# Attention pairs and feed-forward blocks in one program, with tiles of h turned between other work and the output weights loaded in pair 6

### Which function is being tuned?

```python
# x: (4, 4096, 1024) f32, 16 heads of 64
x = x + attn(layernorm(x), Wq, bq, Wk, bk, Wv, bv, Wo, bo)   # rope, softmax, out @ Wo.T + bo
h0 = layernorm(x)
h = h0
for blk in range(3):
    y = qlora_linear(h, 2 * blk)         # dequantised weight + bias + rank-32 lora
    y = layernorm(y) * g[blk] + b[blk]
    y = gelu(y)
    y = qlora_linear(y, 2 * blk + 1)
    h = y + h
x = x + h
```

### Which lines change?

The third program is gone: its functions become `blocks_*`, called at the end of the second program's functions for each engine, so no barrier lies between. Buffers of the attention part serve the blocks: tiles of h in `hTt`, outputs in `ybt`, second-layer weights in the former preparation buffers. Tiles 0 to 7 of h are cast by ScalarE and turned between the remaining output projections; tiles 8 to 15 are cast by VectorE and turned between outputs 1 to 8 of block 0. In blocks 1 and 2 the last two tiles are turned after outputs 1 and 2. The sums of squares lag three outputs instead of one. Every fourth output of the first layer is evicted by VectorE instead of ScalarE. `wo` is loaded at the start of pair 6. The bias rows and the second weights are requested earlier.

```diff
-                        if p == 7:
+                        if p == 6:
                             g_.wait_ge(pd_done, 384)
                             for q in range(4):
                                 g_.dma_start(wo[:, q * 2048:(q + 1) * 2048], ...
...
# TensorE, after the last step of pair 7
                             out_mm(NUSE + r, arg, 0, 8)
+                            if NOUT + 2 <= arg < NOUT + 10:
+                                transposes(t, arg - NOUT - 2)
+                    blocks_pe(t)
# ScalarE, after the last exponential
-                    rstd2(s, 2)
+                    for k in range(9):
+                        if k < 8:
+                            s.wait_ge(hn_done, k + 1)
+                            cast_h(s, k)
+                        if k >= 1:
+                            evict_hT(s, k - 1)
+                        if k == 3:
+                            rstd2(s, 2)
                     rstd2(s, 3)
+                    blocks_act(s)
# VectorE, after the last output projection
-                    for g in range(10, 16):
+                    v.drain()
+                    cast_v(v, 8)
+                    cast_v(v, 9)
+                    for g in range(12, 16):
                         h_norm(g)
+                    v.drain()
+                    blocks_dve(v)
...
+                TP = ({k: 7 + k for k in range(1, 9)}, {1: 30, 2: 31}, {1: 46, 2: 47})
+                LAG = 3
+                def blocks_pe(t):
+                    for b in range(3):
+                        t.wait_ge(wl_ld[0], 16 * (b + 1))
+                        if b > 0:
+                            t.wait_ge(h2_done, 16 * b - 2)
+                        for k in range(32 + LAG):
+                            if k < 32:
+                                tb, o = k // 8, k % 8
...
+                                if o == 0:
+                                    t.wait_ge(hT_done, 16 * b + 4 * (tb + 1))
...
+                                if k in TP[b]:
+                                    transposes(t, TP[b][k])
+                            if k >= LAG:
+                                kk = k - LAG
+                                tb, o = kk // 8, kk % 8
+                                t.wait_ge(sq_done, 32 * b + kk + 1)
...
# VectorE, in block b
+                                if k % 4 == 3:
+                                    v.wait_ge(y1_done, n + 1)
+                                    v.tensor_scalar(out=y_at(tb, o), in0=ybank1(k),
+                                                    scalar1=col_b1(b, o), scalar2=None,
+                                                    op0=ALU.add).then_inc(yv_done, 1)
+                                    v.drain()
...
+                                v.tensor_tensor(ysq[:, o * 512:(o + 1) * 512], y_at(tb, o),
+                                                y_at(tb, o), ALU.mult).then_inc(sq_done, 1)
+                            if b == 0 and 1 <= k < 7:
+                                cast_v(v, 9 + k)
...
# GpSimd, after pair 7
+                def blocks_gp(g_):
+                    g_.wait_ge(b2_ld, 48)
+                    for b in range(2):
+                        for g in range(16):
+                            wait_cast(g_, 16 * b + g)
+                            g_.tensor_tensor(h[:, g * 1024:(g + 1) * 1024],
+                                             h[:, g * 1024:(g + 1) * 1024],
+                                             b2b[b],
+                                             ALU.add).then_inc(hb2_done, 1)
```

More of the change, by code:

```diff
@@ L705, in uses_ended @@
                     return [row for row in PLAN[p] if row[0] + row[1] == n]
+                b2_ld = sem("b2_ld")
+                hb_done = sem("hb_done")
+                hbv_done = sem("hbv_done")
+                hn_done = sem("hn_done")
+                yv_done = sem("yv_done")
+                tp_done = sem("tp_done")
+                hT_done = sem("hT_done")
+                y1_done = sem("y1_done")
+                ye_done = sem("ye_done")
+                sq_done = sem("sq_done")
+                st_done = sem("st_done")
@@ new lines, in build_nc @@
+                r_done = sem("r_done")
+                v_done = sem("v_done")
+                g_done = sem("g_done")
+                y2_done = sem("y2_done")
+                h2_done = sem("h2_done")
+                x2r_ld = sems("x2r_ld", 2)
+                hb2_done = sem("hb2_done")
+                out_st = sems("out_st", 4)
+                wl1 = prep
+                hTt = (kb[:, 0:4096], kb[:, 4096:8192], qb_[:, 0:4096], wqk[:, 0:4096])
+                ybt = (vb[:, 8192:12288], vb[:, 12288:16384], vb[:, 0:4096], vb[:, 4096:8192])
@@ new lines, in build_nc, with ubank @@
+                ysq = pp[:, 0:4096]
+                rb = pp[:, 4096:5120]
+                lv = pp[:, 5120:6144].bitcast(F32)
+                hb = swb
+                xr = wvb[:, :].bitcast(F32)
+                b2b = (raw[:, :].bitcast(F32), sqb[:, :].bitcast(F32), wout[:, :].bitcast(F32))
+                hTf = kb[:, :].bitcast(F32)
+                def ubank(k):
+                    tile = ps_m if k < 8 else ps_x
+                    return tile[:, (k % 2) * 512:(k % 2) * 512 + 512].bitcast(BF16)
@@ new lines, in ybank1, with y_at, n_ye, wait_cast @@
+                def ybank1(k):
+                    return ps_m[:, ((k + 2) % 4) * 512:((k + 2) % 4) * 512 + 512]
+                def y_at(tb, o):
+                    return ybt[tb][:, o * 512:o * 512 + 512]
+                def n_ye(n):
+                    return n - n // 4, n // 4
+                def wait_cast(e, k):
+                    if 8 <= k < 16:
+                        e.wait_ge(hbv_done, k - 7)
+                    else:
+                        e.wait_ge(hb_done, k + 1 if k < 8 else k - 7)
@@ new lines, in transposes @@
+                def transposes(t, k):
+                    wait_cast(t, k)
+                    if k == 0:
+                        t.wait_ge(exp_done, NS)
+                    if k == 8:
+                        t.wait_ge(aux_free, NUSE + len(REST))
+                    if k >= 2:
+                        t.wait_ge(hT_done, k - 1)
+                    for c in range(NCH):
+                        ins = t.transpose(ubank(k)[:, c * 128:(c + 1) * 128],
+                                          hb[:, (k % 2) * 1024 + c * 128:
+                                             (k % 2) * 1024 + (c + 1) * 128], identb)
+                    ins.then_inc(tp_done, 1)
@@ new lines, in cast_h, with cast_v @@
+                def cast_h(s, k):
+                    g = k % 16
+                    if k >= 2:
+                        s.wait_ge(tp_done, k - 1)
+                    s.activation(hb[:, (k % 2) * 1024:(k % 2) * 1024 + 1024],
+                                 h[:, g * 1024:(g + 1) * 1024], AF.Identity).then_inc(hb_done, 1)
+                def cast_v(v, k):
+                    g = k % 16
+                    v.wait_ge(tp_done, k - 1)
+                    v.tensor_copy(hb[:, (k % 2) * 1024:(k % 2) * 1024 + 1024],
+                                  h[:, g * 1024:(g + 1) * 1024]).then_inc(hbv_done, 1)
@@ new lines, in evict_hT, with blocks_sy @@
+                def evict_hT(s, k):
+                    g = k % 16
+                    s.wait_ge(tp_done, k + 1)
+                    s.activation(hTt[g // 4].rearrange("p (c t) -> p c t", c=NCH)[
+                                     :, :, (g % 4) * 128:(g % 4) * 128 + 128],
+                                 ubank(k).rearrange("p (c t) -> p c t", c=NCH),
+                                 AF.Identity).then_inc(hT_done, 1)
+                def blocks_sy(sy):
+                    for i in range(2, 6):
+                        if i % 2 == 0:
+                            sy.wait_ge(y1_done, 32 * (i // 2))
+                        else:
+                            sy.wait_ge(y2_done, 32 * (i // 2))
+                        sy.dma_start((wl0[:], wl1[:])[i % 2], w_bf[i]).then_inc(wl_ld[i % 2], 16)
+                    for g in range(16):
+                        sy.wait_ge(h2_done, 32 + g + 1)
+                        sy.dma_start(out_d[g * 128:(g + 1) * 128, :],
+                                     hTf[:, (g % 4) * 1024:(g % 4) * 1024 + 1024]
+                                     ).then_inc(out_st[g % 4], 16)
+                    for i in range(4):
+                        sy.wait_ge(out_st[i], 64)
@@ new lines, in blocks_gp @@
+                def blocks_gp(g_):
+                    g_.wait_ge(b2_ld, 48)
+                    for b in range(2):
+                        for g in range(16):
+                            wait_cast(g_, 16 * b + g)
[3 more added lines that the diff above has]
+                                             ALU.add).then_inc(hb2_done, 1)
+                    g_.wait_ge(x2_st[0], 128)
+                    g_.wait_ge(x2_st[1], 128)
+                    for g in range(16):
+                        g_.dma_start(xr[:, (g % 2) * 1024:(g % 2) * 1024 + 1024],
```

(165 more changed lines are left out.)

268 lines of the change are left out of this document (16 added, 252 removed).

### Where does the old version spend its time?

How to read it: one execution, slowest core, us unless ns; L and a number is a source line. 1 busy time by engine, 2 the same in 40 slices (tenths; PEclk the granted TensorE clock), 3 DMA queues, 4 the chain that set the end, 5 groups by cost and what they waited for, 6 DMA issues and landing times. The chain is left out here.

```text
span 1882.4 us, 32754 instructions; the slowest of 8 cores (1862.2 to 1882.4 us)
## 1 busy us (share of the span) xinstructions
PE 1668.4 (89%) x10754; PEld 621.0 (33%) x10754; DVE 896.5 (48%) x1415; ACT 1448.2 (77%) x1490; POOL 267.6 (14%) x221
## 2 busy tenths in 40 slices
PE   2668999999999999999999998579984889999799
PEld 1443233233233233223223322122233335444334
DVE  3654654653553663663454564245672343233533
ACT  4555999999999999999999999678827485675480
POOL 0010000000000000000000000023306116028700
PEclk9888999999999999999999999889996899999899
DMA  8434212212221321311321221793322010113203
GB/s 250 142 83 90 66 37 60 74 46 63 68 65 40 79 62 30 85 49 37 85 52 35 68 71 35 154 275 104 113 105 100 1 46 7 50 58 129 72 27 153
DMA packets 69584, 148.93 MB, mean 79 GB/s; under 512 B 8752, under 2 KB 28592, under 8 KB 68400
## 3 DMA queue, kind: packets, MB, share of 16 engines
q1 hardware_dynamic: 50544, 116.68, 19.6%
q0 software_dynamic: 18880, 30.16, 9.2%
HBM read 122.95 MB, written 33.03 MB: 83 GB/s over the span
## 5 line engine op out<-in xcount | busy, mean ns | idle before, releaser
L889 ACT ACTIVATE pp<-ps_s,biasM 128x1024 bf16<-128x1024 f32 x1024 | 1096.9, 1115 | 122.5 <-PE ps_s L723 98.2
L720 PE MATMUL ps_s<-qb,kb 64*128 64x512 bf16 x1024 | 394.7, 388 | 40.7 <-ACT pp L889 36.5
L723 PE MATMUL ps_s<-qb,kb 64*128 64x512 bf16 x1024 | 396.7, 390 | 0.0
L736 PE MATMUL ps_o<-pp,vb 128*64 128x512 bf16 x1024 | 319.8, 394 | 4.7 <-DVE oraw L913 4.5
L738 PE MATMUL ps_o<-pp,vb 128*64 128x512 bf16 x1024 | 319.9, 394 | 0.0
L1189 POOL DMA_DIRECT2D qc<-qwT_in x96 | 51.2, 534 | 1109.6 <-DVE tS L982 1106.3
L746 PE MATMUL ps_d<-pp,mats 128*32 128x512 bf16 x2048 | 205.8, 392 | 0.0
L720 PEld LDWEIGHTS ps_s<-qb,kb 64*128 64x128 bf16 x1024 | 94.5, 93 | 336.5 <-issue 335.4
L283 PE MATMUL ps_x<-XT,wqk 128*128 128x512 bf16 x712 | 202.4, 389 | 0.7 <-issue 0.6
L1375 PE MATMUL ps_m<-hT,rop 128*128 128x512 bf16 x768 | 189.3, 392 | 0.0
L1404 PE MATMUL ps_m<-wl,yb 128*128 128x512 bf16 x768 | 170.5, 379 | 0.0
(11 more groups left out here) (124 smaller groups left out, 1779.3 us busy)
## 6 DMA issues: line engine op xcount, KB each, us to landing
sc<-sT_in SPq DMA_DIRECT2D x96, 256.0 KB
xt<-x_in SPq DMA_DIRECT2D x32, 512.0 KB, 5.4
swb<-raw SPq DMA_DIRECT2D x192, 64.0 KB, 2.0
qc<-qwT_in POOLq DMA_DIRECT2D x96, 128.0 KB, 4.2
w_bf<-wout SPq DMA_DIRECT2D x48, 256.0 KB, 4.3
XT<-x_in SPq DMA_DIRECT2D x16, 512.0 KB, 11.2
x2scr<-XT SPq DMA_DIRECT2D x16, 512.0 KB, 2.6
xr<-x2scr POOLq DMA_DIRECT2D x16, 512.0 KB, 3.6
```

The source lines that it names most:

```text
L720: t.matmul(ps_s[:, o0:o0 + 512], kb[0:64, k0:k0 + 128], qb_[0:64, q0:q0 + 512], start=True, stop=True, tile_position=(0, 0))
L723: t.matmul(ps_s[:, o0 + 512:o0 + 1024], kb[64:128, k0:k0 + 128], qb_[64:128, q0:q0 + 512], start=True, stop=True, tile_position=(64, 0)).t ...
L736: t.matmul(ps_o[0:64, :], vb[:, v0:v0 + 64], pp[:, b0:b0 + 512], start=(kt == 0), stop=(kt == 31), tile_position=(0, 0))
L889: s.activation(pp[:, (j % NPB) * 1024:(j % NPB) * 1024 + 1024], ps_s[:, (j % 2) * 1024:(j % 2) * 1024 + 1024], AF.Exp, bias=biasM[:, p % 2 ...
```

### How fast was the old version?

| what | before |
|---|---|
| median of 3 runs | 1884.81 us (1876.51 to 2023.79) |
| profiled execution, its own time | 1883.97 us |
| its span, slowest core | 1882.4 us |
| mean granted TensorE clock, by core | 0.963 to 0.968 |
| busy: TensorE | 1668.4 us (89%) |
| busy: ScalarE | 1448.2 us (77%) |
| busy: VectorE | 896.5 us (48%) |
| busy: GpSimd | 267.6 us (14%) |

### Faster or slower?

New time over old: 0.9685, so faster.

The changed kernel takes 1823.51 us (median of 9 runs) against 1884.51 us for the kernel before (10 runs): a ratio of 0.9685, 95% interval 0.9668 to 0.9703, about 61 us or 3.2% faster. The forecast was 1829 us. The upper ends of the ranges (2013.67 and 2023.79 us) are disturbed executions, which the ratios leave out.

The account below looks back on a forecast made before the run. The prediction took neither changed stretch as bound by TensorE's work, with ScalarE pacing the pairs. Gains of 13 us at pair 7, 30 at the seam and 13 in the blocks sum to 56 us: 1829 us, range 1800 to 1857.

Parts of the forecast that it names:

- Seam, forecast 30 us: Between attention pairs and block 0: of 56 us from 1415 to 1471, 26 us stay and 30 us are gained.
- GpSimd's additions holding up VectorE: In the seam: about 12 us kept after the change for VectorE held up by GpSimd.
- Eight tiles still to be turned between outputs: In the seam: 8 us kept after the change for turning eight tiles between the first outputs of block 0.
- The 56 us: Stretch from 1415 us, where TensorE did nothing, to 1471 us, where the blocks came to their steady pace.
- Output weights loaded a pair earlier: Start of pair 7: TensorE's 15.0 us wait for output weights goes, part returns as late scales; 13 us gained.
- The engine that paces the pairs: Attention pairs: ScalarE was said to pace them, working only 20.98 us in the 40 us from 1200.
- Block 1's first layer, forecast 4 us: TensorE was busy 60.53 of 66 us; lag of three and shared evictions give perhaps 4 us.
- Block 2's first layer, forecast 5 us: GpSimd busy 39.97 of 56 us, TensorE 40.92; additions stay, the lag hides some: 5 us gained.
- Two seams between the blocks: Passages from one feed-forward block to the next: 4 us gained for the two.
- The way to the other side: GpSimd's block 0 additions fall on VectorE's projection tail, delaying normalisations and casts; seam grows, whole takes about 1895 us.

### Why was the prediction right, and where it was not?

The main cause of the 61 us is the seam between the attention pairs and the feed-forward blocks: from the last exponential to the first matmul of block 0 it fell from 67.9 to 34.6 us, because the 16 tiles of h are turned beside output projections and first-layer outputs. With the tiles turned in a row again, still in one program, seam and block 0's first layer together went from 112.7 back to 138.9 us (145.7 before the change). So 26 us come from hiding the turning, and some 7 us are left for the missing program boundary and the rest of the change. With GpSimd's additions held back in both arrangements, hiding the turning is worth 19.7 us. What the missing boundary is worth by itself was not measured.

- **Seam, forecast 30 us:** of 56 us between TensorE's standstill and the blocks' steady pace, 26 were to stay. Measured 33.3 us, less 0.3 us in block 0's first layer. Two of the terms that were to stay can be compared. GpSimd's additions holding up VectorE were put at 12 us; with the additions held back the seam and block 0's 32 outputs took 98.3 instead of 109.3 us, so 11.0. Eight tiles still to be turned between outputs were put at 8 us; with the additions held back, block 0's 32 outputs took 66.9 us with these tiles between them and 61.5 without, so 5.4. The step left out that block 0 leans on the lag of three as well: with the sums of squares one output behind, seam and first layer took 122.1 us, a gain of 23.6 instead of 33.0. So it is partly luck that 30 came so near.
- **The core that was read.** The 56 us, and in them a square on VectorE that took 10.41 us beside GpSimd's additions, come from the slowest core. Such a square (9.5 to 11.4 us) is found on four cores, where block 0's first layer took 81.1 to 83.7 us before; on the other four no square beside the same additions took over 2.6 us, and the layer took 71.9 to 74.6 us. After the change it takes 78.1 us on all. So on the slowest core this layer gained 5.2 us, where the median lost 0.3. Read strictly, the steady pace began on that core at 1474 us and not at 1471.
- **Output weights loaded a pair earlier, forecast 13 us** (15 us of waiting, less 2 that come back). Measured 10.4 us: pair 7 fell from 186.4 to 176.0 us, and with the load put back alone it took 186.1 us. The step was sound, what comes back undersized: VectorE's longest wait for scales rose from 6.1 to 11.7 us, and TensorE behind it waited 5.9 us at once. By how much is less sure, since in three other runs with the early load pair 7 took 174.1 to 174.2 us on the chip of the 186.1 us, 12 us less.
- **The engine that paces the pairs.** The prediction took it to be ScalarE. From 120 to 1200 us in the kernel before, TensorE was busy 1034.05 of 1080 us and ScalarE 981.96; of ScalarE's 122.5 us of idle time before exponentials it waited 98.2 us for scores from TensorE. No term of the sum hangs on it.
- **Block 1's first layer, forecast 4 us.** Measured 3.5 us (69.3 to 65.8). The step named two causes, the lag of three and the shared evictions, and the lag does most of it: with the lag alone undone the layer took 70.3 us, with the evictions alone undone 67.2 us, of which the 32 outputs took the same 62.4 us as with the change.
- **Block 2's first layer, forecast 5 us, "the lag hides some".** Net 4.9 us (83.6 to 78.7). The size was right, the lag's part too small: with the lag alone undone the layer took 91.4 us, 12.7 more, and longer than before the change. So the rest of the change makes this layer worse by some 8 us (91.4 against 83.6) and the lag hides that as well. Which part makes it worse is open; VectorE's evictions among GpSimd's additions and the later order of the scalings were not tried at lag one.
- **Two seams between the blocks, forecast 4 us together.** Measured 3.0 and 2.9 us.
- **The way to the other side** was that GpSimd's additions would fall on VectorE's projection tail and make the seam longer. They do fall there: a normalisation of 811 ns took 1727 ns on average. It costs 11.0 us, a third of what hiding the turning and dropping the boundary gain.

By the medians the stretches gained 55.7 us, against a forecast of 56. That is so close because the term that was put too large (pair 7, by 2.6 us) and those put too small (the seam by 3 us, the seams between blocks by 2 us) nearly cancel, which is luck; the time, which the slowest core sets, fell by 61 us.

### What carries over to other kernels?

A stretch in which TensorE only turns tiles for one other engine runs at that engine's pace, and the granted clock in it was 0.50 here; the first two outputs behind it still took 3.43 and 3.41 us instead of 1.73. So interleave such tiles with real matmuls (26 us here, 19.7 with GpSimd's additions out of the way; how much of it is the clock was not measured). If a side product such as a sum of squares feeds TensorE from VectorE, take it several outputs late: going back from three to one cost 8.7, 4.5 and 12.7 us here, while giving a quarter of the evictions back to ScalarE cost 1.4, 1.4 and 1.0 us. Before a GpSimd pass is moved, look at which VectorE instructions it will run beside: held back by one layer it gave 11 us and took 7 and 14 us elsewhere. And look at all cores before a wait of one core is put into a sum: the square that cost 10 us on four cores cost under 3 us on the other four.

### What did the runs show of the hardware?

Some VectorE instructions wait for GpSimd's additions, and others beside them do not: normalisations, casts and squares, which read and write only SBUF, do; sums with an operand in PSUM do not, nor do the statistics, though these too are in SBUF alone. VectorE in the changed kernel, then GpSimd (the timeline: start us, us, engine, line, operation):

```profile
1389.92 1.27 DVE L1264 TENSOR_TENSOR XT<-XT,ps_x 128x512 f32<-128x512 f32 x2
1391.32 1.29 DVE L1270 BATCH_NORM_STATS2 st<-XT 128x6 f32<-128x512 f32 x2
...
1392.86 2.21 DVE L1251 TENSOR_SCALAR XT<-XT,mv,rs 128x1024 f32<-128x1024 f32 x1
...
1408.07 0.81 DVE L1251 TENSOR_SCALAR XT<-XT,mv,rs 128x1024 f32<-128x1024 f32 x1
...
1414.20 7.04 DVE L1251 TENSOR_SCALAR XT<-XT,mv,rs 128x1024 f32<-128x1024 f32 x4
```

```profile
1384.78 9.73 POOL L820 TENSOR_TENSOR XT<-XT,raw 128x1024 f32<-128x1024 f32 x4 [29.56 <-DMA wout<-rows_in]
1394.69 9.96 POOL L820 TENSOR_TENSOR XT<-XT,raw 128x1024 f32<-128x1024 f32 x4 [0.18 <-ACT swb L782]
1413.83 5.42 POOL L820 TENSOR_TENSOR XT<-XT,raw 128x1024 f32<-128x1024 f32 x2 [9.17 <-DVE swb L788]
```

With GpSimd idle at 1408 the normalisation takes 0.81 us; beside the additions 2.21 us, and four of them 7.04 us. A cast took 1761 ns on average here and 689 ns with the additions held back. The sums with one operand in PSUM (1.27 us for two) and the statistics (1.29 us for two) keep their time beside the same additions. The Trainium skill, page "SBUF — State Buffer", section "Who interferes with whom", says that VectorE and GpSimd share one port pair under an exclusive lock, and that casts and tensor_scalar can take it. The trace agrees: the normalisation, a tensor_scalar, took 2.21 us beside an addition and 0.81 us without.

The wait can last through a run of additions, but need not. In the kernel before, 16 additions ran without a gap. On the slowest core a square that began within them took 10.41 us (with the next, begun behind them, 10.73); GpSimd's and VectorE's timelines of that core:

```profile
1429.55 36.88 POOL L1340 TENSOR_TENSOR XT<-XT,b2b 128x1024 f32<-128x1024 f32 x16 [64.42 <-DMA b2b<-rows_in]
```

```profile
1456.32 10.73 DVE L1477 TENSOR_TENSOR ysq<-yb 128x512 bf16<-128x512 bf16 x2 [35.57 <-ACT yb L1442]
```

The first ended with the last addition, at 1466.7 us against 1466.4. Three other cores show the same (9.5, 10.1 and 11.4 us). On the remaining four, squares got through between the same additions in 0.5 to 2.6 us each; core 7, where the 16 additions ran from 1427.46 to 1465.11 us:

```profile
1458.61 1.81 DVE L1477 TENSOR_TENSOR ysq<-yb 128x512 bf16<-128x512 bf16 x1 [0.68 <-ACT yb L1442]
```

What decides between the two is open. Gaps between the additions are not needed to get through: with block 0's additions held back, all 16 again ran without a gap (39.05 us), and on every core the longest scaling beside them took 2.6 us. In the changed kernel, where the later additions follow casts one by one, TensorE's longest wait for a square is 3.6 us instead of 9.5.
